# Attention with the weighted values of two key steps in three blocks instead of four

## The diff under test

Two steps `s` and `s + 1` become one body of the loop. The cut between the two parts of a step's values is no longer at 256 queries but at 344 for even steps and 176 for odd ones; the second part of the even step (168 queries) and the first of the odd step (176) follow each other with nothing between. Between the three blocks stand three, three and two scores, with two, one and one units of maxima.

```diff
+    CUTS = (344, 176)
...
             def weighted_values(b, s, part):
                 kt, g = s % KT, s // KT // HALVES
-                queries = slice(part * BANK // 2, (part + 1) * BANK // 2)
+                cut = CUTS[s % 2]
+                queries = slice(part * cut, cut + part * (BANK - cut))
...
+            def unit_of_maxima(b, s, n):
+                hs = s // KT
+                if has_maxima(b, hs):
+                    use = max_use(b, s, n)
+                    maxima.max_scores(pe, (hs // HALVES + 1) % GROUPS, hs % HALVES, 2 * (s % KT) + n, use, use)
...
-                for s in range(SLOTS):
+                for s in range(0, SLOTS, 2):
...
-                    for j in range(PER_GROUP):
-                        scores(b, s, j)
-                        if j % 2 == 0 and has_maxima(b, hs):
-                            use = max_use(b, s, j // 2)
-                            maxima.max_scores(pe, next_g, half, 2 * kt + j // 2, use, use)
-                        if j == 1:
-                            late_values(b, s, 0)
-                    if turns_maxima(b, s):
-                        turn_max(b, s)
+                    scores(b, s, 0)
+                    unit_of_maxima(b, s, 0)
+                    scores(b, s, 1)
+                    scores(b, s, 2)
+                    unit_of_maxima(b, s, 1)
+                    late_values(b, s, 0)
+                    scores(b, s, 3)
+                    scores(b, s + 1, 0)
+                    unit_of_maxima(b, s + 1, 0)
+                    scores(b, s + 1, 1)
                     late_values(b, s, 1)
-                    if b and s in PROJECT:
-                        project(b - 1, *PROJECT[s], S_USE[b, s, "project"])
+                    late_values(b, s + 1, 0)
+                    scores(b, s + 1, 2)
+                    unit_of_maxima(b, s + 1, 1)
+                    scores(b, s + 1, 3)
+                    if turns_maxima(b, s + 1):
+                        turn_max(b, s + 1)
+                    late_values(b, s + 1, 1)
+                    if b and s + 1 in PROJECT:
+                        project(b - 1, *PROJECT[s + 1], S_USE[b, s + 1, "project"])
```

More of the change, by code:

```diff
@@ L989, in _ @@
             for b in range(batches):
-                for s in range(SLOTS):
+                for s in range(0, SLOTS, 2):
                     hs, kt = s // KT, s % KT
-                    g, half = hs // HALVES, hs % HALVES
-                    next_g = (g + 1) % GROUPS
+                    half, group = hs % HALVES, hs // HALVES
                     if kt == 0:
-                        pe.wait_ge(maxima.max_in[half], 2 * MAX_ROWS * 16 * (GROUPS * b + g + 1) + maxima.MAX_IN0)
+                        pe.wait_ge(maxima.max_in[half], 2 * MAX_ROWS * 16 * (GROUPS * b + group + 1) + maxima.MAX_IN0)
@@ L996, in _ @@
                         if half == 0 and has_maxima(b, hs):
-                            pe.wait_ge(maxima.loaded[next_g], 16 * maxima.LOADS * (b + 1 + (g + 1) // GROUPS))
-                    for j in range(PER_GROUP):
-                        scores(b, s, j)
-                        if j % 2 == 0 and has_maxima(b, hs):
-                            use = max_use(b, s, j // 2)
-                            maxima.max_scores(pe, next_g, half, 2 * kt + j // 2, use, use)
-                        if j == 1:
-                            late_values(b, s, 0)
@@ L1005, in _ @@
-                    if turns_maxima(b, s):
-                        turn_max(b, s)
-                    late_values(b, s, 1)
-                    if b and s in PROJECT:
-                        project(b - 1, *PROJECT[s], S_USE[b, s, "project"])
+                            pe.wait_ge(maxima.loaded[(group + 1) % GROUPS], 16 * maxima.LOADS * (b + 1 + (group + 1) // GROUPS))
+                    scores(b, s, 0)
+                    unit_of_maxima(b, s, 0)
+                    scores(b, s, 1)
+                    scores(b, s, 2)
```

## The program it belongs to

```python
xn = _layernorm(x)
q = (xn @ Wq).reshape(B, T, 16, 16); k = (xn @ Wk).reshape(B, T, 4, 16); v = (xn @ Wv).reshape(B, T, 4, 16)
k = jnp.repeat(k, 4, axis=2); v = jnp.repeat(v, 4, axis=2)
weights = softmax(einsum('bqhd,bkhd->bhqk', q, k) * 0.25)
s = einsum('bhqk,bkhd->bqhd', weights, v).reshape(B, T, 256) @ Wo
h = silu(xn @ wg.T) * (xn @ wu.T)
g = silu(h @ wd.T)
return x + s * g
```

## The kernel as it stood

| what | value |
|---|---|
| median of three runs | 3198.67 us (3198.57 to 3199.22) |
| the profiled execution | 3199.28 us, span 3197.5 us |
| TensorE (PE) busy | 3105.1 us, 97% |
| VectorE (DVE) busy | 2779.6 us, 87% |
| ScalarE (ACT) busy | 2601.6 us, 81% |
| PE, DVE, ACT busy from 2000 to 2500 us | 496.4, 484.4, 475.8 us of 500 |
| granted TensorE clock from 1000 us on | 1.00 |

### Its profile

The page is one execution under the profiler, slowest core; times in us unless marked ns, Lnnn a source line. Parts: engine busy times, 40 slices in busy tenths (PEclk is TensorE's granted clock), DMA queues, the critical chain, the costliest instruction groups (busy, mean ns, idle before and its releaser), DMA issues.

```text
span 3197.5 us, 76328 instructions
## 1 busy us (share of the span) xinstructions
PE 3105.1 (97%) x30021; PEld 1063.5 (33%) x30021; DVE 2779.6 (87%) x3021; ACT 2601.6 (81%) x5025; POOL 780.8 (24%) x1090
## 2 busy tenths in 40 slices
PE   6999999998999999999999999999999999999997
PEld 3666666651222222222222222222222222222222
DVE  6555555559999999999999999999999999999992
ACT  2444444436999999999999999999999999999996
POOL 3545555430020202021212122121212020212121
PEclk9999999997999999999999999999999999999998
DMA  2333222330233233323242423232333323232312
GB/s 91 92 92 90 81 90 84 92 102 23 75 75 85 67 88 62 98 56 98 60 102 56 105 58 95 84 69 83 75 86 73 88 62 91 59 98 56 104 33 95
DMA packets 323496, 253.67 MB, mean 79 GB/s; under 512 B 126848, under 2 KB 283776, under 8 KB 323200
## 3 DMA queue, kind: packets, MB, share of 16 engines
q1 hardware_dynamic: 323200, 249.56, 29.3%
HBM read 155.06 MB, written 93.32 MB: 78 GB/s over the span
## 4 chain that ended last, share of the span: by engine, by line
PE 69%; ACT 6%; issue 1%; DMA 0%; DVE 0%; POOL 0%; ACTq 0%; POOLq 0%; SPq 0%; DVEq 0%
PE psum L956 33%; PE psum L943 20%; PE psum L123 12%; ACT probs L1050 5%; PE psum L977 3%; ACT o_sum L1026 1%; PE psum L966 1%; DMA inv_wide<-inverses 0%; DMA inverses<-inv_b 0%; POOL y_b L1141 0%; DVE minus_max L152 0%; DMA sum_b<-outputs 0%; POOL y_b L1143 0%; DMA outputs<-o_sum 0%; ACTq L1049 0%
## 5 line engine op out<-in xcount | busy, mean ns | idle before, releaser
L152 DVE TENSOR_REDUCE minus_max<-psum 128x1 f32<-128x1024 f32 x2048 | 2345.8, 1215 | 73.4 <-PE psum L123 63.8
L1050 ACT ACTIVATE probs<-psum 128x512 f32<-128x512 f32 x4096 | 2192.6, 595 | 127.5 <-PE psum L943 60.6
L956 PE MATMUL psum<-probs,v_ones 128*32 128x256 f32 x16384 | 1310.7, 391 | 21.4 <-ACT o_sum L1026 21.4
L943 PE MATMUL psum<-q_stack,k_stack 50*128 50x512 f16 x4096 | 1267.7, 383 | 2.4 <-POOL ident_half L1107 2.4
L123 PE MATMUL psum<-k_stack,q_stack 48*128 48x512 f16 x4096 | 1225.3, 386 | 15.1 <-DVE minus_max L152 13.9
L956 PEld LDWEIGHTS psum<-probs,v_ones 128*32 128x32 f32 x16384 | 325.8, 108 | 805.8 <-issue 429.0
L943 PEld LDWEIGHTS psum<-q_stack,k_stack 50*128 50x128 f16 x4096 | 251.9, 93 | 865.9 <-ACT probs L1050 780.4
L1118 POOL TENSOR_TENSOR max_scaled<-minus_max,max_unit 128x16 f32<-128x16 f32 x127 | 28.1, 221 | 1226.7 <-DVE minus_max L152 1226.6
L472 DVE SCALAR_TENSOR_TENSOR h_t<-psum,silu_gate 128x512 f32<-128x512 f32 x192 | 132.8, 692 | 205.1 <-ACT silu_gate L712 205.1
L601 PE MATMUL psum<-xn_high,w_half 128*128 128x512 f16 x768 | 292.7, 381 | 12.1 <-issue 12.1
L601 PE MATMUL psum<-xn_low,w_half 128*128 128x512 f16 x768 | 292.5, 381 | 0.0
(11 more groups left out here) (106 smaller groups left out, 1571.9 us busy)
## 6 DMA issues: line engine op xcount, KB each, us to landing
q_stack<-q_parts SPq DMA_DIRECT2D x768, 64.0 KB, 2.6
outputs<-o_sum SPq DMA_DIRECT2D x128, 256.0 KB, 2.0
x_t<-x SPq DMA_DIRECT2D x32, 512.0 KB, 4.4
q_parts<-parts SPq DMA_DIRECT2D x64, 256.0 KB, 2.3
gate_rows<-gate_t SPq DMA_DIRECT2D x32, 512.0 KB, 3.2
x_b<-x SPq DMA_DIRECT2D x16, 1024.0 KB, 8.3
gate_b<-gate_rows SPq DMA_DIRECT2D x16, 1024.0 KB, 11.4
o_b<-outputs SPq DMA_DIRECT2D x64, 256.0 KB
```

Of the source, the lines that this page charges most:

```text
L152: self.nc.vector.tensor_reduce(self.minus_max[:, half, unit:unit + 1], self.psum[:, bank:bank + 2].rearrange("p a n -> p (a n)"), AX.X, AL ...
L943: pe.matmul(psum[:, use % S_BANKS], maxima.k_stack[rows, g, kt * P:(kt + 1) * P], maxima.q_stack[rows, g, half, HEAD_AT[j]], start=True, s ...
L956: ins = pe.matmul(psum[32 * j:32 * j + 32, O_BANK, queries], maxima.v_ones[:, g, kt], probs[:, kt % NR, HEAD_AT[j], queries], start=(kt == ...
L1050: nc.scalar.activation(probs[:, kt % NR, j], psum[:, use % S_BANKS], ACT.Exp, scale=SCORE_SCALE).then_inc(s_read, 1)
```

## Expected

TensorE was taken to set the pace, with VectorE saturated in the half without projections. Savings of 18 us against costs of 47 us made 29 us slower, shaded to 20: 3218 us, range 3178 to 3262.

## Timing with the edit

Run time stayed within half a per cent, up by 0.31%.

| what | before | after |
|---|---|---|
| median | 3198.35 us (3196.97 to 3199.22, 8 runs) | 3208.27 us (3207.15 to 3210.55, 8 runs) |
| ratio, 95% interval | | 1.0031 [1.0022, 1.0039] |
| span of the profiled execution | 3197.5 us | 3205.7 us |
| start of a projection to the start of the next, four steps later: with a transpose of the maxima between, without | 9.87, 9.63 us | 9.85, 9.86 us |
| the same for the last two projections of a batch, eight steps apart | 18.74 us | 19.02 us |

A forecast was written before the change was run, and what follows sets the result against it.

The forecast's parts named there:

- TensorE sets the pace, VectorE stands close behind.: Attention stage: eight half steps of TensorE take 8.87 us, eight row maxima on VectorE 9.14 us.
- In the half without projections VectorE has nearly no idle time, and a faster TensorE gains nothing.: About half of a batch's 64 steps: VectorE falls behind by 0.03 us per half step, catching up only where TensorE projects.
- the 1.11 of the prediction: Half step on TensorE, one score group and one block of weighted values: 0.32 + 0.22 + 0.57 = 1.11 us.
- One block fewer saves 0.25 us: Values blocks and score groups on TensorE: one switch of each fewer per two steps, about 0.11 + 0.14 = 0.25 us.
- the products without partner give back 0.21 us: Groups of 7, 5 and 4 products: one left over in the first two, nine rounds replace eight, costing 0.21 us.
- 18 us of savings: Net 0.04 us per two steps over 250 pairs near projections, 10 us, plus 8 us for the copy of outputs.
- 8 us for the wait of a values block for the copy of the outputs: Longer first group covers part of the copy of the outputs: at most 21.4 us, counted as 8 us.
- 24 us for ScalarE's read: After each of 120 projections the third score waits about 0.2 us for ScalarE's 0.47 us read: 24 us.
- 15 us for the second unit: Second maximum waits for the reduction two before it, 0.15 to 0.35 us where VectorE lags: some 15 us.
- The price of 20 us: Whole kernel: net slowdown, counted as 29 us and shaded to 20 us; slower was given 0.60.
- a loss of 8: Saturated half, without projections: 0.03 us lost per pair of steps, 8 us in all.
- Its other side: Whole kernel: projections absorb VectorE's lag, the waits vanish, only savings stay, 3178 us; faster was given 0.27.

## Looking back

### Why the prediction was right, and what its sum got wrong

The kernel became 9.9 us slower (3198.35 to 3208.27 us). The prediction said slower, at 3218 us, and its range held the time. It named the two waits that cost the time; most terms of its sum were off, and part of the errors cancelled.

**The main cause.** TensorE's new order is faster, but it asks for more buffers than there are at one moment. The first group of two steps now holds three scores and two units of maxima. Scores have three banks and units have two pairs of banks. Behind each of the 120 projections, which use a score bank themselves, the third score waits until ScalarE has read the projection (0.47 us), and TensorE stands for about 0.2 us. In the next pair of steps the second unit waits for VectorE's reduction of the unit two earlier. An interval of four steps from one projection to the next grew from 9.63 to 9.86 us; where a transpose of the maxima lies between, it stayed (9.87 and 9.85 us), since the order before lost 0.23 us there by itself. With the new order left out only in the pairs behind a projection the kernel took 3201.95 us, with it only there 3208.97 us: the loss lies there. The two waits together cost 1.46 us in the 32 steps of a batch with projections: with the order of before behind the projections and shorter reductions, that is without either wait, these took 76.67 us, with both 78.13.

**"TensorE sets the pace, VectorE stands close behind."** Right. With reductions over 768 instead of 1024 scores the intervals of the kernel before did not change at all (9.63 and 9.87 us), while the changed kernel went from 3208.27 to 3158.80 us. So in the steps without projections the change moved the limit from TensorE to VectorE, and of the whole chain that ended last VectorE had 0% before and 27% after. The Trainium skill, TensorEngine Tiling (Array Packing), section PSUM Bottleneck, warns that packing speeds up TensorE but not the evacuation of PSUM. Here no packing was added, but the regrouped products sped up TensorE, and the runs agree: in the stretch without projections VectorE, which reduces out of PSUM, held the new order at 74.14 us, and with shorter reductions it took 72.07.

**"In the half without projections VectorE has nearly no idle time, and a faster TensorE gains nothing."** Nearly right in its outcome, 74.37 to 74.14 us, but not in its reason. By the starts of the score products, eight steps there took 18.46 us before, with either width of reductions: TensorE and its waits (1.15 us for each half step, not the 1.11 of the prediction, which left the waits out) were slower than VectorE's sixteen reductions, 16 x 1.13 = 18.1 us. After the change eight steps take 18.27 us, close to VectorE's pace, and with shorter reductions 17.81. So with VectorE eased 2.05 us per batch were to be had (74.12 to 72.07 us), and 0.23 us were got. (The prediction's 1.14 us for a reduction is an eighth of a stretch that holds the longer end of the last one; from start to start it is 1.13.)

**"One block fewer saves 0.25 us, the products without partner give back 0.21 us, net 0.04 us for two steps."** The sizes held: groups of 0.98, 0.75 and 0.54 us and blocks of 0.72, 0.72 and 0.70 us make 4.41 us, against 4.44. The estimate of four passes for a values block fits too: 88 more queries (344 instead of 256) take 0.15 us, or 1.7 ns each, four times the 0.42 ns of a column at one pass (107 ns for 256).

**"18 us of savings."** Too small for what TensorE could save, and this is the first term that was mis-sized. It counted 8 us for the wait of a values block for the copy of the outputs, where 21.4 us went to 0.4. And it left out a loss of the kernel before: intervals with a transpose of the maxima took 0.23 us longer than those without. With shorter reductions the new order makes this 0.06 us (9.83 and 9.77). With VectorE eased the whole change gains 27.8 us (3186.58 to 3158.80 us), although it still contains the wait for ScalarE; with the order of before behind the projections as well, so that both waits are away, it gains 40.3 us (to 3146.28). With full reductions only about 14 us of this came out, so the 18 us are near it by luck.

**"24 us for ScalarE's read and 15 us for the second unit, added up."** The read's 0.2 us behind 120 projections was the right size. The second term failed as a sum: the two waits do not stand one after the other but beside each other. While the third score is held, VectorE catches up, and the second unit is then only 0.06 us late; without the first wait it is 0.23 us late. Taking one wait away shortened the stretch with projections by 0.22 us (the read) or 0.66 us (the reductions), both by 1.46 us. That is 21.9 us in 15 batches, not 39.

**The price of 20 us** was thus about double. By the stretches: near the projections 8.4 us were saved (0.56 us in each of 15 batches, 77.23 to 76.67 us) and 21.9 us lost to the two waits; the stretch without projections gained 3.2 us, where the prediction had a loss of 8; 2.4 us were gained ahead of the first projection. That makes 7.9 of the 8.2 us between the two profiled executions, against its -18 + 39 + 8 = 29, which it shaded to 20 without a reason of its own. That the measured 9.9 us lie within the range owes something to this and to the width of the range. Its other side, 3178 us with the savings alone, does not follow from 18 us of savings either, which would make 3181.

Not settled: whether another order, with one unit in the first group and two in the second, would avoid the wait for VectorE at full reductions. It was not tried. Nor was a remedy found for the read: with the projection moved ahead of the middle block the kernel took 3242.22 us, since the projection then waited itself until ScalarE had read a score that had just been written.

### What to carry to other kernels

Before regrouping work on the engine that sets the pace, follow each ring of buffers through the new order: a group that holds as many items as its ring has buffers waits for any other read that falls in between (here one read of 0.47 us for another purpose). Waits for different readers in the same cycle cannot simply be added: one can hide the other, and an experiment that removes only one of them may seem to refute both. When two engines are within a few per cent of each other, what a change on the first is worth is seen by easing the second in both versions: here that turned a loss of 9.9 us into a gain of 27.8 us.

### What the runs showed that was not expected

Moving a projection of 0.76 us forward by less than two microseconds cost 34 us in all (3242.22 against 3208.27 us), the most of any run that kept all the work: 0.3 us in each interval (10.15 against 9.85 us). A reduction of 1024 scores comes every 1.13 us (four in 4.61 us, the last of them lasting 1.22) and one of 768 every 0.87 us (three in 2.69 us, the last of them lasting 0.96), so the time follows the width and little is fixed.

Most of what shorter reductions gave the kernel before (3199.44 to 3186.58 us) had nothing to do with the steady loop: 7.2 us were gained before its first score product, where units of maxima wait for VectorE (all 29 such waits of that kernel lie ahead of its first projection).
